# A graph layer's first stage with aggregation ahead of the weights and channels on partitions, and nodes permuted inside their tiles

**Profile.** The page is one execution under the profiler, slowest core; times in us unless marked ns, Lnnn a source line. Parts: engine busy times, 40 slices in busy tenths (PEclk is TensorE's granted clock), DMA queues, the critical chain, the costliest instruction groups (busy, mean ns, idle before and its releaser), DMA issues. The chain is left out here.

```text
span 379.2 us, 4512 instructions; the slowest of 8 cores (370.8 to 379.2 us)
## 1 busy us (share of the span) xinstructions
PE 334.5 (88%) x1565; PEld 259.9 (69%) x1565; DVE 295.8 (78%) x535; ACT 145.7 (38%) x245; POOL 37.0 (10%) x59
## 2 busy tenths in 40 slices
PE   2989956977999989869996999998999979989992
PEld 0355755755888867538964787786888858868882
DVE  1427758899887998899999866897867777886875
ACT  1366846153437133420466544217222442331211
POOL 0122000000022003200000000000000000000342
PEclk9999968996999999968999999999899999999997
DMA  7999950000068805504646412102221221000110
GB/s 189 263 312 321 301 196 2 0 0 0 29 91 137 161 1 83 83 2 111 203 156 189 140 37 83 41 16 79 79 61 62 85 83 57 28 29 28 44 42 28
DMA packets 23247, 36.49 MB, mean 96 GB/s; under 512 B 2328, under 2 KB 15064, under 8 KB 23224
## 3 DMA queue, kind: packets, MB, share of 16 engines
q1 hardware_dynamic: 19080, 30.62, 26.3%
q0 software_dynamic: 3856, 5.51, 9.1%
q10 hardware_dynamic: 288, 0.08, 0.1%
HBM read 26.76 MB, written 4.19 MB: 82 GB/s over the span
## 5 line engine op out<-in xcount | busy, mean ns | idle before, releaser
L83 PE MATMUL f_pY<-Dhi,whi 128*128 128x512 f32 x140 | 58.4, 417 | 11.2 <-DVE wlo L657 5.2
L83 PE MATMUL f_pY<-Dlo,whi 128*128 128x512 f32 x140 | 57.6, 412 | 0.0
L83 PE MATMUL f_pY<-Dhi,wlo 128*128 128x512 f32 x140 | 57.1, 408 | 0.0
L83 PEld LDWEIGHTS f_pY<-Dhi,whi 128*128 128x128 f32 x140 | 27.7, 198 | 20.8 <-DVE wlo L657 5.7
L1470 DVE TENSOR_TENSOR E<-E,adj 128x512 f32<-128x512 f32 x32 | 22.1, 691 | 20.2 <-ACT E L1323 20.2
L466 ACT CAST Dhi<-Dt 128x1036 fp32r<-128x1036 f32 x18 | 18.3, 1057 | 50.6 <-DVE Dt L689 21.7
L83 PEld LDWEIGHTS f_pY<-Dhi,wlo 128*128 128x128 f32 x140 | 27.8, 199 | 6.8
L83 PEld LDWEIGHTS f_pY<-Dlo,whi 128*128 128x128 f32 x140 | 27.8, 199 | 6.5
L1359 ACT ACTIVATE th<-rz 128x512 f32<-128x512 f32 x16 | 10.1, 632 | 56.1 <-DVE rz L1498 56.1
L83 PE MATMUL f_pY<-Ahi,msgh 128*128 128x512 f32 x64 | 26.3, 411 | 6.0 <-DVE Alo L1476 6.0
L632 DVE TENSOR_TENSOR Dlo<-Dt,Dhi 128x1036 fp32r<-128x1036 f32 x18 | 21.4, 1234 | 6.8 <-ACT Dhi L466 6.8
(11 more groups left out here) (237 smaller groups left out, 810.1 us busy)
## 6 DMA issues: line engine op xcount, KB each, us to landing
adj<-in_adjT SPq DMA_DIRECT2D x32, 256.0 KB, 2.8
w<-in_l_w SPq DMA_DIRECT2D x10, 512.0 KB, 11.7
even<-in_conv_w SPq DMA_DIRECT2D x2, 1152.0 KB, 18.8
x<-in_x SPq DMA_DIRECT2D x4, 512.0 KB, 17.7
odd<-in_conv_w SPq DMA_DIRECT2D x2, 1024.0 KB, 19.8
y<-xlo POOLq DMA_DIRECT2D x4, 512.0 KB, 7.0
n_x<-x_scratch SPq DMA_DIRECT2D x16, 128.0 KB, 2.4
out<-outt SPq DMA_DIRECT2D x16, 128.0 KB, 1.9
```

The lines of the kernel that those rows point to most:

```text
L83: last = nc.tensor.matmul(out, a, b, start=start and k == 0, stop=stop and k == len(steps) - 1)
```

**Timings so far.**

| | before |
|---|---|
| time, median of 3 runs | 380.93 us (378.05 to 382.08) |
| the profiled execution's own time | 381.03 us |
| its span on the slowest core | 379.2 us (cores: 370.8 to 379.2) |
| PE (TensorE matmul) busy | 334.5 us, 88% |
| DVE busy | 295.8 us, 78% |
| ACT (ScalarE) busy | 145.7 us, 38% |
| POOL (GpSimd) busy | 37.0 us, 10% |
| HBM read, written | 26.76 MB, 4.19 MB |

**Reference program.**

```python
def _graph_conv(x, adj, W, b):
    A = adj + jnp.eye(n)
    deg = jnp.sum(A, axis=-1)
    dinv = jnp.where(deg == 0, 0.0, jnp.where(deg == 0, 1.0, deg) ** -0.5)
    norm_adj = dinv[:, :, None] * A * dinv[:, None, :]
    out = jnp.einsum('bnm,bme->bne', norm_adj, jnp.einsum('bnd,de->bne', x, W)) + b
    return jax.nn.relu(out)

# layer 0: x (16, 1024, 256); five groups of 25, 9, 7, 6 and 6 of the first 25 nodes
for g, idx in enumerate(GROUPS):
    h = _graph_conv(x[:, idx], adj[:, idx][:, :, idx], W1[g], b1[g])      # 256 -> 512
    out_g = _graph_conv(h, adj_g, W2[g], b2[g])                           # 512 -> 256
    fused = fused.at[:, idx, :].add(softmax(fusion_w)[g] * out_g)
x = layernorm(x + fused)

# layer 1
h = relu(bn(conv1d(x^T, conv1_w, pad=0)))          # 256 -> 256, 1 tap
h = bn(conv1d(h, conv2_w, pad=8))                  # 256 -> 256, 17 taps along the nodes
x_conv = relu(h + x^T)^T
s = x @ w_se.T + b_se
A = exp(-dist(s)) * adj                            # 1024 x 1024 per batch element
x_nmp = A @ relu(x @ w_msg.T + b_msg)
out = GRU gates of [x_conv, x_nmp] and x           # 3 x 256 columns
x = layernorm(x + out)
```

**Change tried.** The group stage multiplies by the adjacency first: x^T nadjT for all five groups at once (Z), then W1 as the stationary operand (H), W2 (S), and the output aggregation (O), which puts channels instead of nodes on the partitions; b2 enters as one more row of sup2 with a membership row under nadjT, so the separate bias addition goes. The weighted outputs are added in a zeroed tile, which four transposes (F) turn back to nodes on partitions. The order of the group, transpose and conv1 work is rewritten, the normalisation has five phases instead of four, and tile 0 of both batch elements is a load and a phase of its own. The nodes of every tile are permuted on the host by residue mod 4, in x, in both axes of the adjacency and in the output, so the columns of a residue lie in runs of 32 where they lay 4 elements apart. The 17 taps (with a zero 18th) are laid out by sum part, and each part is waited for alone.

```diff
             @block.sync
             def _(sp):
                 def load_x(e):
-                    q, nh = e % 2, 1 - e // 2
-                    sp.dma_start(x1[:, q, 4 * nh:4 * nh + 4, :], t["x"][q][:, 4 * nh:4 * nh + 4, :]).then_inc(x_ld[e], 16)
-
-                sp.dma_start(x0T[:], t["l0_xT"]).then_inc(ld, 16)
+                    bs, ks = PHASES[e]
+                    bs, ks = slice(bs[0], bs[-1] + 1), slice(ks[0], ks[-1] + 1)
+                    sp.dma_start(x1[:, bs, ks, :], t["x"][:, bs, ks, :]).then_inc(x_ld[e], 16)
+
+                def load_w2(k):
+                    sp.dma_start(w2[k], t["l0_w2"][:, k]).then_inc(w2l[k], 16)
+
+                sp.dma_start(small[:], t["l0_small"]).then_inc(gl, 16)
+                sp.dma_start(x0[:], t["l0_x"]).then_inc(ld, 16)
                 for k in range(NG):
                     sp.dma_start(w1[:, k], t["l0_w1"][:, k]).then_inc(w1l[k], 16)
-                    if k == 0:
-                        sp.dma_start(small[:], t["l0_small"]).then_inc(gl, 16)
                 load_x(0)
                 sp.dma_start(w1stage[:], t["conv1_w"]).then_inc(cl, 16)
                 sp.dma_start(bn[:], t["bn"]).then_inc(cl, 16)
-                for k in range(NG):
-                    sp.dma_start(w2[k], t["l0_w2"][:, k]).then_inc(w2l[k], 16)
-                    if k == 0:
-                        sp.dma_start(b2[:], t["l0_b2"]).then_inc(b2l, 16)
-                for e in range(1, 4):
-                    load_x(e)
-                for i in range(DC):
-                    sp.dma_start(even[:, i, :, :], t["conv2_w"][:, i, 0::2, :]).then_inc(wl, 16)
-                    sp.dma_start(odd[:, i, 0:TAPS // 2, :], t["conv2_w"][:, i, 1::2, :]).then_inc(wl, 16)
+                load_x(1)
+                for k in range(3):
+                    load_w2(k)
+                load_x(2)
+                load_w2(3)
+                load_x(4)
+                load_x(3)
+                load_w2(4)
+                for i in (0, 2, 1):
+                    sp.dma_start(even[:, i], t["conv2_w"][:, 0, i]).then_inc(wl[i], 16)
+                    sp.dma_start(odd[:, i], t["conv2_w"][:, 1, i]).then_inc(wl[i], 16)
...
-                        nc.scalar.activation(h4[:, 2 * c + bs.start:2 * c + bs.stop, :, at],
-                                             part_of(h_bank(e, c), e).rearrange("p b (w r) -> p b r w", r=4), ACT.Relu,
-                                             scale=scale[:, 0, c:c + 1], bias=shift[:, 0, c:c + 1]).then_inc(hr, 1)
+                        nc.scalar.activation(
+                            h4[:, 2 * c + bs.start:2 * c + bs.stop, :, at].rearrange("p b r (k w) -> p b r k w", w=WR),
+                            part_of(pH[c], e).rearrange("p b (k r w) -> p b r k w", r=4, w=WR), ACT.Relu,
+                            scale=scale[:, 0, c:c + 1], bias=shift[:, 0, c:c + 1]).then_inc(hr, 1)
...
-                def read_sup1(k):
-                    nc.scalar.copy(sup1[:, k, :], await_fill("U", k)[0:GR, :]).then_inc(gr, 1)
+                def read_z(c):
+                    nc.scalar.copy(zT[:, c, :], await_fill("Z", c)[:, 0:NG * GR]).then_inc(gr, 1)
...
                 def weight_out(k):
 
-                    act.wait_ge(orr, k + 1)
+                    act.wait_ge(om, k + 1)
+                    if k == 0:
+                        act.wait_ge(fz, 1)
                     if k >= 3:
-                        act.wait_ge(fr_g, k - 1)
-                    out = fused if k == 0 else act2[:, k % 2]
-                    nc.scalar.activation(out[:, :, :], pre[:, k % 2], ACT.Relu, scale=wmem[0:GP, k:k + 1]).then_inc(ar, 1)
+                        act.wait_ge(fr_g, k - 2)
+                    out = by_place() if k == 0 else by_node(act2[:, k % 2])
+                    nc.scalar.activation(out, by_node(bank_of("O", k)[:, 0:DC * GR]), ACT.Relu,
+                                         scale=wsm[:, k:k + 1]).then_inc(ar, 1)
...
                 act.dma_start(ident[:], t["ident"]).then_inc(il, 16)
                 act.dma_start(b1[:], t["l0_b1"]).then_inc(b1l, 16)
+                act.dma_start(fw_all[:], t["l0_fw"]).then_inc(b1l, 16)
+                act.dma_start(nadjT[GR:GR + 1], t["l0_member"]).then_inc(b2l, 16)
+                act.dma_start(sup2[GR:GR + 1], t["l0_b2"]).then_inc(b2l, 16)
                 act.wait_ge(wm, 1)
...
-                act.wait_ge(b1l, 16)
-                for step, k in ACT_FILLS:
-                    read_group[step](k)
-                    if step == "S" and k >= 2:
-                        weight_out(k - 2)
-                    if (step, k) == ("U", 4):
-                        act.wait_ge(cl, 32)
-                        nc.scalar.copy(w1hi[:], w1stage[:]).then_inc(cw, 1)
-                    if (step, k) == ("H", 0):
-                        scale_x(0)
-                    if (step, k) == ("H", 4):
-                        scale_x(1)
-                    if (step, k) == ("S", 3):
-                        high_x(0)
+                act.wait_ge(b1l, 32)
+                for c in range(DC):
+                    read_z(c)
+                for k in range(NG):
+                    relu_group(k)
+                act.wait_ge(cl, 32)
+                nc.scalar.copy(w1hi[:], w1stage[:]).then_inc(cw, 1)
+                scale_x(0)
+                read_sup2(0)
+                high_x(0)
+                scale_x(1)
+                read_sup2(1)
+                act.wait_ge(sm, 1)
+                weight_out(0)
+                relu_h(0)
+                read_sup2(2)
+                weight_out(1)
                 high_x(1)
+                read_sup2(3)
+                weight_out(2)
+                scale_x(2)
+                relu_h(1)
+                high_x(2)
+                read_sup2(4)
                 weight_out(3)
                 weight_out(4)
-                scale_x(2)
-                relu_h(0)
-                high_x(2)
                 scale_x(3)
+                relu_h(2)
                 high_x(3)
-                relu_h(1)
+                scale_x(4)
+                relu_h(3)
                 high_x(4)
-                relu_h(2)
-                relu_h(3)
                 relu_h(4)
...
-                def bias_out(k):
-
-                    v.wait_ge(om, k + 1)
-                    if k >= 2:
-                        v.wait_ge(ar, k - 1)
-                    nc.vector.tensor_tensor(pre[:, k % 2], bank_of("O", k)[0:GP, :].rearrange("p (b d) -> p b d", b=B),
-                                            b2[:, k, :].unsqueeze(1).to_broadcast([GP, B, D]), ALU.add).then_inc(orr, 1)
-
                 def add_out(k):
 
-                    if k == 0:
-                        return
                     v.wait_ge(ar, k + 1)
                     if k > 1:
                         v.wait_ge(fr_g, k - 1)
-                    nc.vector.tensor_tensor(fused[:, :, :], fused[:, :, :], act2[:, k % 2], ALU.add).then_inc(fr_g, 1)
+                    nc.vector.tensor_tensor(by_place(), by_place(), by_node(act2[:, k % 2]), ALU.add).then_inc(fr_g, 1)
 
                 def sum_pairs(i):
 
+                    v.wait_ge(wl[i], 32)
                     nc.vector.tensor_tensor(taps(1, i), taps(0, i), taps(2, i), ALU.add).then_inc(gs, 1)
...
                 def y_part(co, p, odd):
 
-                    return y[:, co, :, :].rearrange("p b (w r) -> p b w r", r=4)[:, :, :, 2 * odd + p]
+                    return y[:, co, :, :].rearrange("p b (k r w) -> p (b k) r w", r=4, w=WR)[:, :, 2 * odd + p, :]
+
+                def by_tile(x):
+
+                    return x.rearrange("p (q w) -> p q w", w=WR)
...
                             nc.vector.scalar_tensor_tensor(
-                                view, bank.rearrange("p (b w) -> p b w", b=B),
...
+                v.wait_ge(b1l, 32)
+                link(nc.vector.tensor_reduce(wrec[:, :], fw, axis=AX, op=ALU.max))
+                nc.vector.tensor_scalar(wmax[:, :], wrec[:, :], -1.0, None, ALU.mult).then_inc(wm, 1)
...
-
-                v.wait_ge(b2l, 16)
-                for k in range(NG):
-                    bias_out(k)
-                    if k:
-                        add_out(k - 1)
-                    if k == 0:
-                        v.wait_ge(x_ld[1], 16)
-                        norm(1)
-                    if k == 1:
-                        for e in (2, 3):
-                            v.wait_ge(x_ld[e], 16)
-                        norm(2)
-                    if k == 2:
-                        low_x(0)
+                v.wait_ge(x_ld[1], 16)
+                norm(1)
+                low_x(0)
+                v.wait_ge(x_ld[2], 16)
+                norm(2)
+                add_out(1)
                 low_x(1)
-                add_out(NG - 1)
-                v.wait_ge(fr_g, NG - 1)
-                nc.vector.tensor_tensor(x1[0:GN, :, 0, :], x1[0:GN, :, 0, :], fused[0:GN], ALU.add).then_inc(fadd, 1)
+                add_out(2)
+                v.wait_ge(x_ld[3], 16)
+                norm(3)
```

(197 more changed lines are left out.)

19 lines of the change are left out of this document (8 added, 11 removed).

**Predicted.** The prediction took TensorE to be busy most of the opening, up to the first conv2 matmul, and DVE to be full at the end of conv2. Sum: 381 - 4 - 5 = 372 us, range 363 to 379.

**After the run.** Change in run time: +0.67%.

| | before | after |
|---|---|---|
| time, median of 9 runs | 380.64 us (377.33 to 382.08) | 383.26 us (382.37 to 400.67) |
| ratio after / before | | 1.0067, 95% interval 1.0038 to 1.0096 |
| spans of the cores in the profile | 370.8 to 379.2 us | 376.1 to 380.8 us |
| first conv2 matmul starts, median of 8 cores | 60.4 us (58.0 to 64.4) | 69.3 us (68.8 to 69.8) |
| from there to the end of the last conv2 matmul, median | 129.3 us | 126.4 us |

The kernel became slower by 0.7%. The run of 400.67 us is one in the chip's slower state, with one die at a lower clock, and the ratio leaves it out. The last three lines are read from the timeline of every core: conv2 starts 8.9 us later in the median core, and 2.9 + 1.0 us of that come back behind it. The slowest core sets the time, and it lost less than the median one: the cores used to differ by 8.4 us, and now differ by 4.7 us.

A forecast was written before the change was run, and what follows sets the result against it.

The forecast's parts named there:

- the price of the hidden step: Opening, on TensorE: eighty new records should need about 10 us, scaled from sixteen records with 64 columns in 2.00 us.
- The prediction's own way to end slower: Opening: eighty records run at the supports' pace, 19 us and not 10, ending at 386 us; slower by over 1%: 0.05.
- The gain of 4 us in the opening: Up to the first conv2 matmul: conv2 was taken to start about 4 us sooner, chiefly by waits that go.
- the wait of 2.99 us for taps: Opening: DVE's wait for taps before the first conv2 matmul, to go because tap sum part 0 is loaded first.
- the conv1 wait behind it: Opening: the conv1 wait behind DVE's 2.99 us wait for taps, claimed to go with it; no size of its own.
- The gain of 5 us at the end of conv2: End of conv2, DVE full: sixteen y updates save 16 x 0.45 = 7.2 us of DVE, 5 us counted on the path.
- The wait of 5.2 us for wlo: TensorE's wait for DVE's wlo, placed at the end of conv2 and cited for the 5 us counted there.

**Why the prediction was wrong.**

The forecast was 372 us, or 9 us less: 4 us gained in the opening, 5 us at the end of conv2. The kernel went from 380.6 to 383.3 us, a ratio of 1.0067 (1.0038 to 1.0096).

**The main cause.** The hidden step of the group stage became eighty records (instructions as the trace lists them, two for each fp32 matmul) with 64 moving columns each, and TensorE ran them at the lower level of its clock (1.2 in place of 2.4 GHz). The step took 17.30 us, and the supports and transposes behind it 3.68 and 1.82 us where the same work took 1.94 and 1.04 us later in the same trace. The first clock record of the changed kernel's traces, to the upper level, comes only when the step is over (33.4 to 36.6 us on the eight cores). conv2 then started 8.9 us later in the median core. With the operands of this step swapped, so that twenty records stream 512 columns, and nothing else changed, the clock rose within the step (17.2 to 19.9 us), the step took 11.14 us on the slowest core, conv2 started 6.7 us sooner, and the kernel took 377.4 us, a ratio of 0.9923 to the kernel before: that one step accounts for about 1.0067 - 0.9923 = 1.4%, or 5.5 us, of the time. That run's hidden layer lies with nodes on partitions, so it prices the step and is no finished kernel.

**The step of the prediction that failed** is the price of the hidden step, "the eighty new ones should need about 10 us", where they took 17.30 us. It was scaled from sixteen records with 64 columns that had taken 2.00 us in the kernel before. Those ran right behind wide projections, with the clock up, as this row of the kernel before shows (start us, us):

```profile
12.76 5.36 PE L907 MATMUL f_pY<-w,x0T 128*64 128x512 f32 x12
```

The change took the wide projections away, and the price went along without the clock that belonged to it. It isn't only a matter of starting cold: with four wide matmuls put at the head of TensorE's queue, the adjacency transposes ran in 0.44 us in place of 0.71 us, yet the granted clock fell to 0.50 ahead of the narrow step or within it and stayed there until the step was over, and the ratio stayed at 1.0043 (1.0016 to 1.0069). On the core that held the clock longest, a narrow record started every 0.11 us at 1.00 and every 0.21 us at 0.50. Eighty of them would take about 9 us at the one and 17 us at the other, an estimate from these spacings: 10 us was sound for the upper level, and the level was what the prediction had wrong.

The prediction's own way to end slower put the step at 19 us and the kernel at 386 us, near what came, and gave "slower by over 1%" a chance of 0.05. That it came so near is luck in part: it took the pace from the supports, eight records with 256 columns in 1.94 us at the upper level, and not from the clock.

The Trainium skill, page "TensorE: Matmul & The Clock Gate", section "What's actually happening", says that the slow clock is the default and that activity releases it. The changed kernel agrees in that it starts slow (the adjacency transposes take 0.71 us, and 0.44 us behind wide matmuls). The narrow step is not explained by it: with the wide matmuls at the head of the queue, TensorE was busy for 5.00 of 5.00 us from 20 to 25 us, and the granted clock stayed at 0.50. There the measurement decides. The same page's section "Seeing it yourself" warns that clock events in a trace can't always be trusted. The events of these traces agree with the durations where both were compared (the narrow records above), but ahead of the first event the profile prints 1.00: it does so from 14 to 31 us in the changed kernel, and the supports just behind, which it shows at 1.00 too, took 3.68 us, 1.9 times their later duration.

**The gain of 4 us in the opening was not there.** It rested on the wait of 2.99 us for taps in the slowest core, and on the conv1 wait behind it. The wait for taps did go, but on the other cores it had been between 0 and 2.7 us, and the median core began conv2 at 60.4 us, not at 64.4 us. Even with the hidden step at 11.14 us, near the forecast 10, conv2 began at 62.6 us in the median core. What the change did do, and what hides part of the loss in the metric, is to make the cores alike: conv2 starts between 68.8 and 69.8 us on all of them, where it had been 58.0 to 64.4 us.

**The gain of 5 us at the end of conv2 was nearly right in size, and one of its reasons was misread.** A y update fell from 1138 to 744 ns (not to 688 ns, the time on contiguous columns); there are 20 of them (not sixteen), so DVE saved about 7.9 us. With the runs of 32 alone put into the kernel before, it took 376.9 us, a ratio of 0.9897 (0.9866 to 0.9927), or 3.9 us less. The wait of 5.2 us for wlo, which was to shrink by it, isn't at the end of conv2: in the kernel before it ends at 88.14 us, and the first y update starts at 138.2 us. It is 5.2 us in the changed kernel too. The waits of TensorE that did shrink are two others, among the y updates, from 142 to 168 us. In the kernel before they are

```profile
PE f_pT L1618 <- DVE ss L1448: 4.5, 1, 4.5
PE f_pY L83 <- DVE wlo L660: 2.3, 2, 1.7
```

and in the changed kernel 3.7 and 0.6 us (slowest core of each). With the runs of 32 alone the second of them was gone on six of the eight cores. So the near hit of this term is in part luck.

The Trainium skill, page "SBUF — State Buffer", section "Door 1: The DMA port swizzle", says that SBUF is read in lines of 16 bytes and that each access to a new line costs; the fall from 1138 to 744 ns, with the step between elements cut from 16 to 4 bytes, agrees.

**The sum as measured.** 3.9 us gained by the runs of 32, and about 6.5 us lost by the rest (1.0067 / 0.9897 = 1.0172), of which about 5.5 us by the hidden step. Each of the ratios carries about 0.3% either way, or 1 us, so the last microsecond is within the noise; what falls to it, the order of the queues, the phase of tile 0 alone and the loads by sum part, was not taken apart. Why the granted clock stays low under these records, while it rises under the wide ones, stays open: the two forms differ in columns, in weight loads and in count at once.

**What to carry to other kernels.**

Fewer columns for TensorE don't mean less time: here eighty records with 64 columns took 17.30 us, and twenty with 512 took 11.14 us. A short duration read behind wide work belongs to that place in the queue and to the clock there, so price a moved step at both levels of the clock before you count on one, and where either operand can be the moving one, try both. Where a page prints full clock, compare the durations of equal work, since a stretch ahead of the first clock record looks the same. When the slowest core's trace shows a wait, look up when it happens, and at the other cores, before counting it, because a metric of the slowest core mixes the typical path with the spread.

**What had not been expected.**

- The granted clock fell with TensorE busy without a gap: with the wide matmuls at the head of the queue, from 1.00 to 0.50 between 15 and 16 us on a core whose narrow records had begun at 12.87 us. A busy share of 100% in the page says nothing about the clock.
- The activation that writes h4 reads PSUM in runs of 32 where it read every fourth column, and takes 0.78 us for 512 columns as it took 0.76 us; what had cost DVE 0.39 us per update cost ACT nothing.
- Swapping the operands of the hidden step doubled the columns streamed, 20 x 512 against 80 x 64, and still shortened the step from 17.30 to 11.14 us, by the clock alone: at the same level the two forms come to about the same time, by the spacing of their records (80 x 0.21 and 20 x 0.85 us at the lower level, 80 x 0.11 and 20 x 0.43 us at the upper).
